# The lead-in before the first attention batch: operands of the first batch stored in two halves, loaded on two queues, and the work around them reordered

**Profile.** The page is one execution under the profiler, slowest core; times in us unless marked ns, Lnnn a source line. Parts: engine busy times, 40 slices in busy tenths (PEclk is TensorE's granted clock), DMA queues, the critical chain, the costliest instruction groups (busy, mean ns, idle before and its releaser), DMA issues.

```text
span 1060.4 us, 20152 instructions
## 1 busy us (share of the span) xinstructions
PE 1008.4 (95%) x6546; PEld 687.8 (65%) x6546; DVE 506.2 (48%) x1167; ACT 508.2 (48%) x1378; POOL 193.4 (18%) x225
## 2 busy tenths in 40 slices
PE   5999999999999988899999999999999999999986
PEld 3677777777778863564765765765765665665653
DVE  5031123312134464565665665665665566565541
ACT  3344454444444332465465465465465465454433
POOL 5020111101011013213213213213204204200000
PEclk9999999999999996999999999999999999999989
DMA  8422111103100155241451451351362262234110
GB/s 258 146 73 67 59 49 65 45 31 130 38 30 31 41 182 96 100 121 31 135 154 30 123 163 32 107 172 39 96 176 46 78 186 53 70 102 89 31 41 21
DMA packets 66440, 93.79 MB, mean 88 GB/s; under 512 B 11872, under 2 KB 52832, under 8 KB 66400
## 3 DMA queue, kind: packets, MB, share of 16 engines
q1 hardware_dynamic: 60128, 88.83, 29.7%
q10 hardware_dynamic: 6272, 4.46, 1.3%
HBM read 59.41 MB, written 33.59 MB: 88 GB/s over the span
## 4 chain that ended last, share of the span: by engine, by line
PE 84%; DVE 5%; ACT 3%; issue 2%; DMA 1%; ACTq 1%; SPq 0%; POOL 0%; DVEq 0%; POOLq 0%
PE PS L865 26%; PE PS L1146 7%; PE PS L1043 6%; PE PS L1095 6%; PE PS L1076 5%; PE PS L1111 5%; PE PS L852 4%; PE PS L1009 3%; PE PS L1177 3%; DVE nm L1943 3%; PE PS L988 2%; PE PS L1030 2%; PE PS L1097 2%; PE PS L1133 2%; PE PS L1155 1%
## 5 line engine op out<-in xcount | busy, mean ns | idle before, releaser
L865 PE MATMUL PS<-arena 128*128 128x256 f32 x1024 | 314.1, 421 | 0.0
L1943 DVE TENSOR_REDUCE nm<-PS 128x1 f32<-128x512 f32 (+3 forms) x352 | 207.2, 636 | 92.5 <-PE PS L1097 92.4
L1498 ACT ACTIVATE arena<-PS 128x512 f32<-128x512 f32 x256 | 152.2, 600 | 171.7 <-PE PS L1133 170.5
L1344 ACT ACTIVATE arena<-PS 64x8 f32<-64x8 f32 x512 | 88.1, 172 | 193.3 <-PE PS L852 189.9
L852 PEld LDWEIGHTS PS<-arena 128*72 128x72 f32 x1024 | 129.4, 141 | 69.5 <-ACT arena L1344 6.6
L865 PEld LDWEIGHTS PS<-arena 128*128 128x128 f32 x1024 | 155.5, 192 | 0.0
L1111 PE MATMUL PS<-Q,K 98*128 98x512 bf16 (+3 forms) x512 | 120.6, 301 | 8.7 <-ACT arena L1498 4.6
L852 PE MATMUL PS<-arena 128*72 128x8 f32 x1024 | 122.2, 191 | 0.0
L1095 PE MATMUL PS<-K,Q 96*128 96x256 bf16 (+3 forms) x512 | 114.2, 306 | 6.2 <-DMA K<-qk_d 4.5
L1713 DVE SCALAR_TENSOR_TENSOR arena<-arena 128x512 f32<-128x512 f32 x16 | 11.1, 694 | 224.3 <-ACT arena L1355 224.3
L1097 PE MATMUL PS<-negmask,identb 128*128 128x128 bf16 (+2 forms) x352 | 87.4, 248 | 0.0
(11 more groups left out here) (233 smaller groups left out, 1294.8 us busy)
## 6 DMA issues: line engine op xcount, KB each, us to landing
qk_d<-QB SPq DMA_DIRECT2D x24, 512.0 KB, 3.1
Q<-qk_d SPq DMA_DIRECT2D x32, 192.0 KB, 3.7
K<-qk_d SPq DMA_DIRECT2D x32, 192.0 KB, 4.2
gt_d<-arena SPq DMA_DIRECT2D x16, 256.0 KB, 2.5
wx_d<-arena SPq DMA_DIRECT2D x16, 256.0 KB, 2.4
XT<-xt_d SPq DMA_DIRECT2D x8, 512.0 KB, 4.6
GT<-gt_d SPq DMA_DIRECT2D x8, 512.0 KB, 5.9
WX<-wx_d SPq DMA_DIRECT2D x8, 512.0 KB, 6.7
```

The costliest lines, as they stand in the source:

```text
L865: mm = pe.matmul(o, lhs, rhs, start=first, stop=last, skip_group_check=True)
L1344: s_.activation(HB[0:ST, nxt], PS[0:ST, 7, 0:B], ACT.Tanh).then_inc(c_h.sem, 1)
L1498: s_.activation(PR[:, g % 2, j, at:at + T], PS[:, bank, :], ACT.Exp, scale=SCORE_SCALE).then_inc(t_e.sem, 1)
L1943: v_.tensor_reduce(nm[:, g, h:h + n, i], PS[:, u % 3, 0:n * (i + 1) * P].rearrange("p (n w) -> p n w", n=n), AX.X, ALU.max, negate=True).t ...
```

**Starting point.**

| | us |
|---|---|
| median of 3 runs | 1059.08 |
| lowest, highest | 1058.23, 1061.97 |
| the profiled execution | 1062.24 |
| its span | 1060.4 |
| PE busy in the span | 1008.4 (95%) |
| DVE, ACT, POOL busy | 506.2, 508.2, 193.4 |

**Task.**

```python
x = L0_attn_x
xn = layernorm(x)
s = recurrent(xn)        # h = tanh(h @ A + u @ Bm) over 512 steps; gates; @ W_out + b_out + xn
g = silu(cell(xn))       # gated cell over 64 steps, then a dense output layer with tanh
x = x + s * g
xn = layernorm(x)
s = attention(xn)        # 16 heads of 16 channels, causal softmax, output projection
g = silu(experts(xn))    # 2 nearest of 32 prototypes, weighted by distance, rank-16 maps, bias
return x + s * g
```

**Patch.** The store of batch 0's query and key is split by tokens: the early halves are stored during the recurrence, and only the late halves in the lead-in. The three loads of K of group 0 go to ScalarE's queue, those of Q stay with SyncE. TensorE gets four more dummy products between `distance` and `mix`. VectorE turns the products of `mix` into `YS` before `odds_apart`, and runs `choose` after the maxima of group 0. ScalarE runs `hidden(1, 1)` and `hidden(1, 2)` after the maxima's rows are sent. GpSimd takes `roots` before `add_final`, which waits for `YS`. In the first stage the two value products move from steps 8 and 9 to 6 and 7, and VectorE evicts them before `gather_statistics`.

```diff
-FILL = (5, 12, 10)
+FILL = (5, 12, 4, 10)
...
+        def load_part(queue, g, at, n, c):
+            heads = slice(g * GH, (g + 1) * GH)
+            first = PAIRS[at][0]
+            parts = qk_d[0:n, 1] if c else qk_d[first:first + 1, 0].broadcast_to([n, HD, H, T])
+            queue.dma_start((K6 if c else Q6)[at * HD:(at + n) * HD, heads, :],
+                            parts[:, :, heads].rearrange("r d h t -> d r h t")).then_inc(q_ld[g].sem, 16)
...
+            def save_first(late):
+                to = slice(late * HALF, (late + 1) * HALF)
+                for n in range(SPLIT):
+                    if late:
+                        if n == 0:
+                            sp.wait_ge(q_e.sem, q_e.at(0, 4))
+                        elif n == 1:
+                            sp.wait_ge(q_1.sem, q_1.at(0, 2))
+                        else:
+                            sp.wait_ge(q_2.sem, q_2.at(0, 2))
+                    elif n == 0:
+                        sp.wait_ge(f_q, 4)
+                    sp.dma_start(qk_d[n, :, :, :, to].rearrange("c d h t -> (c d h) t")
+                                 .rearrange("(m p) t -> p m t", p=P), QB[:, n, :, to]
+                                 ).then_inc(q_st.sem if late else f_st, 16)
...
             save_half(B // 2 - 1, 0, 1)
+            save_first(0)
             save_half(B // 2 - 1, 1, 1)
...
-            for n in range(SPLIT):
-                save_operands(0, n)
-            for g in range(G):
-                if g == 2:
-
-                    sp.wait_ge(m_ld[0].sem, m_ld[0].at(0, 2))
+            save_first(1)
+            sp.wait_ge(f_st, 16 * SPLIT)
+            sp.wait_ge(q_st.sem, q_st.at(0, SPLIT))
+            for at, n in BLOCKS:
+                load_part(sp, 0, at, n, 0)
+            load_operands(0, 1, False)
+            sp.wait_ge(m_ld[0].sem, m_ld[0].at(0, 2))
+            for g in range(2, G):
                 load_operands(0, g, False)
...
             deviations(0, HT)
+            roots(0)
             pool.wait_ge(f_e, 2)
-            pool.wait_ge(q_2.sem, q_2.at(0, 2))
+            pool.wait_ge(y_v.sem, y_v.at(1, KT))
             add_final(1)
-            roots(0)
...
-                side[8].append(lambda: value(b, 0, first))
-                side[9].append(lambda: value(b, 1, first))
+                side[6 if first else 8].append(lambda: value(b, 0, first))
+                side[7 if first else 9].append(lambda: value(b, 1, first))
...
+            pe.wait_ge(f_e, 2)
+            pe.wait_ge(init, 8)
             distance(0)
-
-            pe.wait_ge(f_e, 2)
-            pe.wait_ge(f_p2, 1)
-            pe.wait_ge(init, 8)
+            fill(FILL[2])
             pe.wait_ge(q_r.sem, q_r.at(0, 4))
             pe.wait_ge(d_v.sem, d_v.at(0, 1))
             for m in range(KT):
                 mix(1, m, False)
-            fill(FILL[2])
+            fill(FILL[3])
...
-            second_odds(0)
-            for n in range(3):
-                hidden(1, n)
             for half in range(2):
                 normal_again(1, half)
+            act.wait_ge(f_st, 16 * SPLIT)
+            act.wait_ge(q_st.sem, q_st.at(0, SPLIT))
+            for at, n in BLOCKS:
+                load_part(act, 0, at, n, 1)
+            second_odds(0)
+            hidden(1, 0)
             maxima_high(0, 0)
             take_maxima(0, 0)
+            for n in range(1, 3):
+                hidden(1, n)
...
-                if not first:
-                    finish(b - 1, 0)
+                if first:
+                    for p in range(2):
+                        value(b, p)
+                    gather_statistics(b + 1)
+                    return
+                finish(b - 1, 0)
                 if more:
                     gather_statistics(b + 1)
-                if not first:
-                    finish(b - 1, 1)
+                finish(b - 1, 1)
...
             distance(0)
-            odds_apart(0)
             for m in range(KT):
                 mixed(1, m)
-            choose(0)
+            odds_apart(0)
             dve.wait_ge(f_set, 2)
             stage({}, (0, 0))
+            choose(0)
```

More of the change, by code:

```diff
@@ L263, in two_layers @@
         f_q = sem("f_q")
+        f_st = sem("f_st")
         w_p = sem("w_p")
@@ L505, in load_operands @@
                     hold()
-                heads = slice(g * GH, (g + 1) * GH)
                 for at, n in BLOCKS:
[L508 to L513, removed]
+                    for c in range(2):
+                        load_part(sp, g, at, n, c)
+            def save_first(late):
[13 more added lines that the diff above has]
+                                 ).then_inc(q_st.sem if late else f_st, 16)
             def stage0(b, more, first=False):
```

**Predicted.** The prediction took the stretch before the first scores to be bound by the last store, load issues and last K load, not TensorE. Scores 3.1 us earlier plus 2.0 us later made 5.1: 1059.08 to about 1054.0 us, between 1050.0 and 1057.5.

**Outcome.** The kernel needs nearly the same time, 0.31% less.

| | before | after |
|---|---|---|
| median of 12 runs, us | 1059.05 | 1056.84 |
| lowest, highest | 1058.18, 1062.60 | 1055.11, 1059.89 |
| span of the profiled execution | 1060.4 | 1054.9 |
| its time | 1062.24 | 1056.73 |

The ratio of the times is 0.9969, 95% interval 0.9956 to 0.9983: about 3.3 us faster, 2.2 us by the medians. The profiled execution of before was one of its slower runs and that of after an ordinary one, so the 5.5 us between the two spans overstate the gain.

A forecast was written before the change was run, and what follows sets the result against it.

The forecast's parts named there:

- the shorter late stores: Lead-in before the first attention stage: with half the bytes the last store lands sooner, counted as 2.0 us.
- two queues for the first loads: First loads: issue time before the last K load falls from 3.2 to about 1.3 us, counted as 1.1 us.
- The order of value evictions and statistics: First stage: TensorE's 2.32 us wait for the eviction of the value products goes, counted as 2.0 us.
- the cap: First stage: ScalarE's next exponential, queued behind the normalisation with 1.85 us to spare, limits the gain to about 2 us.
- The smaller moves: Moved `choose`, `hidden` and `roots`: they fall into waits and should neither gain nor cost.
- strongest risk: GpSimd's gate of batch 1: delayed enough to hold `leave` back by more than is won, giving about 1062 us.

**Why the prediction was right, and where one of its terms was wrong.**

The forecast was 1054.0 us, made of three terms; measured were 1056.84 us against 1059.05, with a ratio of 0.9969 (0.9956 to 0.9983), so 2.2 to 3.3 us gained where 5.1 were forecast. The direction and the range held, the likeliest time was too low by 2.8 us: one term of 1.1 us came to nothing, and another was 0.7 us too large.

**Main cause: the shorter late stores.** Storing the early halves of batch 0's query and key during the recurrence leaves half the bytes in the lead-in, where the last store takes 4.17 us to land instead of 5.58, and the first scores come about 1.3 us nearer. Alone on the kernel before, this part ran at 0.9975 of its time (0.9953 to 0.9997), 2.6 us; with it taken out of the change, the ratio was 0.9997 (0.9979 to 1.0015), so most of the gain went with it. In ten of the eleven traces, where it could be read, the last store took 3.9 to 4.2 us to land where the stores were split and 5.5 to 5.6 us where they were whole. The prediction counted 2.0 us for it: right in mechanism, by the trace too large by 0.7 us. It set the halved bytes at 338 GB/s against whole ones (1.5 us less for the last two stores) and added 0.5 us; but where the engines were full the half-size packets moved at about 290 GB/s, so that 512 KB took 1.8 us where 1 MB took 3.1, 1.3 us less. The times say 2.6 us, more than the 1.3 us that the traces show. The difference lies within the intervals, and it goes with TensorE's clock: the executions with the split stores alone had a mean granted clock of 0.9888, those of the kernel before beside them 0.9871, and at equal clock (by a straight line fitted to time against clock) the gain is 1.0 us (standard error 0.3). That the split stores raised the clock is not shown.

**The step that failed: two queues for the first loads.** The prediction gave 1.1 us to issuing K on ScalarE's queue beside Q on SyncE's. It measured nothing: from the first issue to the first scores 7.2 us with two queues and 7.0 us with one, and the time with one queue was 1055.62 us, ratio 0.9966 (0.9947 to 0.9984), as good as the whole change. Issuing did get shorter (1.56 us instead of 3.2 to the last K load), but that load then took 5.58 us instead of 3.78, because the transfer engines stood at full share and about 180 GB/s through the loads in the traces. The Trainium skill, "DMA: Bandwidth & Descriptors", section "Issuing engines are not separate DMA queues", says that transfers issued by different engines run on the same 16 engines and interleave, so that a second issuer saves sequencer time only; this case's traces agree, with 7.0 to 7.2 us from first issue to first scores in four kernels with one queue and 6.9 to 7.3 us in six with two. The prediction saw the full engines and still counted part of the issue time. Holding the next group's loads back until these had landed brought 0.3 us only, so the next group's loads are a small part of what slows K. In that run the 768 KB of the first group moved in about 4.2 us, after 1.1 us from the first issue without a transfer and before 1.6 us more until the landing.

**The order of value evictions and statistics.** The prediction counted 2.0 us: TensorE's wait of 2.32 us for VectorE goes, and ScalarE's normalisation, behind the same statistics, had 1.85 us to spare and becomes the cap. That VectorE's statistics waited on GpSimd is borne out: before, GpSimd's last addition into `X` ended at 436.26 us, and they began at 436.30. The traces show the gain and the cap, though what TensorE waits for is not an exponential but the copy of the outputs behind it: at an equal stretch of half clock the turn of the first outputs comes 1.8 to 2.2 us nearer, and TensorE then waits 1.65 us for the copy. Part of the gain is clock: with the old order it fell around the old wait in all three traces, and the values product took 3.50 to 4.01 us instead of 2.36. What the prediction left out is that the clock can fall in the new wait too. In the trace of the change it did, the turns of batch 1 took 1.72 us instead of 1.04 and, with what followed, 1.4 us were given back before batch 1's first query product. So this part nets 0.4 to 2.2 us. The times don't fix it better: the ratio to the kernel before was 0.9986 (0.9969 to 1.0004) with the old order put back into the change, and 0.9998 (0.9978 to 1.0018) with the new order alone, no gain that can be seen.

**The sum by the traces**: 1.3 + 1.8 to 2.2 = 3.1 to 3.5 us where the clock holds, 1.7 to 2.1 us where it falls, against 2.2 to 3.3 us measured.

**The clock's half speed** after the wait for the loads was not priced by the prediction, and it differed between the two profiled runs (17.1 us before, 10.2 us after). Of the 5.5 us between their spans, 4.1 lie between the first store of the late operands and batch 1's first query product. Another 1.7 lie behind it, in unchanged code, where near 1015 us the trace before has 6.8 us of half clock and that after 3.4, and 0.3 us went the other way ahead of the stores. A single trace doesn't tell what the change does to the clock: with the split stores alone the stretch was 17.1 us again. Over the executions it did rise, from a mean of 0.9872 (87 of the kernel before) to 0.9901 (12 of the changed kernel). But a higher clock is no gain by itself. Keeping TensorE busy with ten more dummy products right up to the landing held full clock through wait and maxima and gave a mean of 0.9922, yet the way to batch 1's first query product shrank by 0.7 us only and the time was 1058.38 us (0.9980 of the kernel before); VectorE's maxima still took 6.7 us from the first scores on, against 7.4 at half clock.

**The four dummy products** before the mix are an explanation of part of the gain that stays open. They kept the mix at full clock (1.88 us instead of 3.64), which the first scores didn't feel: they came 11.5 us after the last store's issue without them and 11.4 with them. But with them taken out of the change the ratio was 0.9990 (0.9968 to 1.0012), two thirds of the gain away, the half clock behind the loads was 17.1 us long again in the trace, and the mean granted clock was 0.9877. The interval still holds the whole gain, and they were not tried alone, so how much of it is theirs is not shown.

**The smaller moves** (choosing prototypes behind the maxima, the later hidden gates, the earlier roots) were not tried alone. In the trace they sit in waits, as forecast; the loss that the prediction named as its strongest risk, by a late gate on GpSimd, did not come, since GpSimd was through at 421.1 us and the product that needs the gate (`leave`, the output layer) began at 423.5.

**What to carry to other kernels.**

Before splitting loads over two queues, look at the transfer engines' share while they land: here they stood at full share, and issuing sooner brought nothing. Moving bytes out of the critical stretch (a store whose first half is ready long before) did bring the landing nearer. When a wait is removed, name the engine that is next in line and its slack, as that is the gain's cap, and ask whether TensorE's idle time there lets the clock fall. A change of 0.3% in a kernel whose own runs spread by 0.4% and more can't be read from one pair of traces. Distances between fixed events, compared at the same clock, show where it acts, but not that the whole execution keeps what is won: with the new order alone that stretch was 3.8 us shorter in the trace, and the kernel was no faster. The mean granted clock of every execution, set beside its time, shows how much of a difference goes with the clock.

**What the runs showed of the hardware.**

- The stretch of half clock after the wait for the loads (3.2 to 5.7 us before the first scores) was 6.8, 10.2, 13.7 or 17.1 us long in the traces of nine of the eleven kernels, though TensorE was busy about 90% of it (6.60 of 7.40 us and 8.21 of 9.00 us in the trace before). With the new order a stretch of 17.1 us put the turn of the first outputs 42.7 us after the scores, 13.7 us 40.7, 10.2 us 40.3 to 40.4, 6.8 us 39.2.
- Other parts move the time as much as the change did. In three of the eleven traces the late stores began at 388.3 to 388.6 us instead of 385.3 to 386.7, with unchanged code before them that bears on TensorE; all three, and two of the others, had 3.4 us of half clock at about 28 us.
- From batch 1's first query product to the end, which no experiment changed, it took 610.7 to 614.6 us.
- Half-size store packets (512 bytes instead of 1 KB) went with a lower rate: in slices of 0.8 us with the transfer engines at full share, the last stores moved 326 to 367 GB/s where they were whole, 281 to 306 GB/s where they were split.
- Over 87 executions of the kernel before, the mean granted clock lay between 0.983 and 0.995 and the time between 1055.1 and 1064.2 us: fourteen at 0.992 took 1055.4 to 1056.6 us, eighteen at 0.984 took 1061.7 to 1064.2 us.
- Between the last bytes of a load and its landing there were about 1.6 us, and 1.1 us between the first issue and the first bytes (the run with the second group's loads held back).
